# A routed feed-forward stage: tokens grouped by expert through HBM, one expert's weights per block of rows

**Profiler page.** The page is one execution under the profiler, slowest core; times in us unless marked ns, Lnnn a source line. Parts: engine busy times, 40 slices in busy tenths (PEclk is TensorE's granted clock), DMA queues, the critical chain, the costliest instruction groups (busy, mean ns, idle before and its releaser), DMA issues.

```text
span 2413.0 us, 43219 instructions
## 1 busy us (share of the span) xinstructions
PE 2038.3 (84%) x13587; PEld 1398.4 (58%) x13714; DVE 1629.4 (68%) x4305; ACT 1030.9 (43%) x3213; POOL 1.2 (0%) x5
## 2 busy tenths in 40 slices
PE   6777888978888886756679999779999999799997
PEld 2113444444444443543368888657777776688886
DVE  6997899699969994457857777635555556324242
ACT  3442444344433441217756667335555555113132
POOL 0000000000000000000000000000000000000000
PEclk8678878987797987557879999899999999899998
DMA  4221111111101111004000000000000000000000
GB/s 169 61 52 36 31 48 44 37 44 43 44 19 44 44 44 49 13 24 165 0 1 1 1 0 0 1 5 5 5 6 5 5 5 1 1 5 9 4 9 9
DMA packets 29329, 65.64 MB, mean 27 GB/s; under 512 B 3036, under 2 KB 9564, under 8 KB 27816
## 3 DMA queue, kind: packets, MB, share of 16 engines
q1 hardware_dynamic: 29224, 64.41, 8.9%
HBM read 59.94 MB, written 2.36 MB: 26 GB/s over the span
## 4 chain that ended last, share of the span: by engine, by line
PE 60%; DVE 22%; issue 11%; ACT 5%; DVEq 1%; DMA 1%; SPq 0%; ACTq 0%
PE gbank L1636 22%; PE ybank L1722 10%; PE ybank L1636 8%; DVE scan_out L1162 5%; PE ybank L1972 4%; PE cbank L1701 3%; PE ybank L1885 3%; DVE scan_out L1148 2%; PE cbank L1982 2%; PE cbank L1897 2%; PE gbank L1910 2%; DVE gs L1120 1%; ACT s_cur L653 1%; DVE a_e L1377 1%; PE gbank L1911 1%
## 5 line engine op out<-in xcount | busy, mean ns | idle before, releaser
L1722 PE MATMUL ybank<-scan_out,ident 128*128 128x512 f32 x512 | 388.4, 850 | 118.4 <-DVE scan_out L1162 118.4
L1701 PEld LDWEIGHTS cbank<-gs,a_part 128*128 128x128 bf16 x5120 | 196.8, 102 | 215.6 <-issue 147.8
L1148 DVE TENSOR_TENSOR_SCAN scan_out<-abar,dbx 128x520 f32<-128x520 f32 x256 | 316.8, 1237 | 4.4 <-ACT abar L638 2.3
L1701 PE MATMUL cbank<-gs,a_part 128*128 128x8 f16 x5120 | 203.4, 168 | 41.4 <-DVE gs L1135 22.7
L1636 PE MATMUL ybank<-m_xmT,w 128*128 128x256 f32 x1024 | 231.5, 381 | 1.0 <-issue 1.0
L1722 PEld LDWEIGHTS ybank<-scan_out,ident 128*128 128x128 f32 x512 | 99.7, 243 | 211.9 <-DVE scan_out L1162 211.6
L653 ACT ACTIVATE s_cur<-cbank 128x16 f32<-128x16 f32 x256 | 46.9, 183 | 385.9 <-PE cbank L1701 385.9
L1636 PEld LDWEIGHTS ybank<-m_xmT,w 128*128 128x128 f32 x1024 | 190.7, 191 | 29.6 <-issue 1.3
L638 ACT ACTIVATE abar<-ee,a_coef 128x512 f32<-128x512 f32 x256 | 184.8, 722 | 11.4 <-issue 7.1
L1162 DVE TENSOR_TENSOR scan_out<-scan_out,bc 128x512 f32<-128x512 f32 x256 | 175.6, 686 | 0.0
L1124 DVE TENSOR_TENSOR dbx<-um,bc 128x512 f32<-128x512 f32 x256 | 174.3, 681 | 0.6 <-DVE pparts L1238 0.3
(11 more groups left out here) (266 smaller groups left out, 3740.1 us busy)
## 6 DMA issues: line engine op xcount, KB each, us to landing
bc<-bcd SPq DMA_DIRECT2D x64, 512.0 KB, 4.8
w<-in_w SPq DMA_DIRECT2D x1, 4096.0 KB
xTc<-in_xT SPq DMA_DIRECT2D x4, 512.0 KB, 4.6
ctxT<-in_ctxT SPq DMA_DIRECT2D x1, 2048.0 KB, 13.7
xtk<-in_x_tok SPq DMA_DIRECT2D x4, 512.0 KB, 9.6
x_tok<-x2c SPq DMA_DIRECT2D x32, 64.0 KB, 2.0
w_xkv<-in_w_xkv SPq DMA_DIRECT2D x1, 2048.0 KB, 12.1
w_o<-in_w_o SPq DMA_DIRECT2D x2, 1024.0 KB, 13.1
```

The lines of the kernel that those rows point to most:

```text
L1148: dve.tensor_tensor_scan(hh[:, u % 2].rearrange("p b t -> p (b t)"), abar[:, u % 2].rearrange("p b t -> p (b t)"), dbx[:, u % 2].rearrange ...
L1701: ins = pe.matmul(cbank[u % 2][:, m * B:(m + 1) * B], a_parts[a][:, k, m * P:(m + 1) * P], gs2[:, g, k * B:(k + 1) * B], start=False, stop ...
L1722: pe.matmul(ybank[d][:, :], ident[:, :], hc[:, u % 2, :], start=False, stop=True, skip_group_check=True).then_inc(hc_used, 1)
```

**Old kernel.**

| What | Value |
|---|---|
| Time, median of 3 (range) | 2422.09 us (2418.55 to 2425.24) |
| Span of the profiled execution | 2413.0 us |
| Last stage in the trace | about 2061 to 2413 us |
| One batch there, first hidden product to the next batch's | 39.7 us |
| TensorE busy, 2110 to 2350 us, per 40 us | 39.3 us, granted clock 1.00 |
| VectorE and ScalarE busy, the same, per 40 us | 13.2 to 14.7 and 9.5 to 10.4 us |
| TensorE busy, 2060 to 2110 us | 35.7 us, granted clock 0.83 |

**Reference program.**

```python
logits = x @ W_router                          # (2048, 4)
expert_idx = argmax(logits, axis=-1)           # one of 4 experts
h = einsum('th,ehi->tei', x, W1) + b1          # 256 -> 1024 for every expert
h = gelu(h, approximate=False)
intermediate = einsum('te,tei->ti', one_hot(expert_idx), h)
y = intermediate @ Wo + bo + x                 # Wo is shared, 1024 -> 256
y = layer_norm(y, ln_gamma, ln_beta)           # eps 1e-12
out = layernorm(x + y)
```

**Patch.** The last stage first routes all 16 tiles of 128 tokens. The rank of a token within its expert comes from two products with 0/1 matrices and scans, and a table tells which expert and which rows each of 11 blocks has. GpSimd scatters the tokens, and then their numbers, into scratch memory in HBM (9.2 MB, filled with zeros earlier). Then 11 blocks of 256 rows run. Each loads one expert's 1 MB of weights, its rows, its bias and its token numbers from HBM on the sync queue, and its results are scattered to the output by token number. The bias goes into ScalarE's GELU, which so runs once for each 128 hidden features.

```diff
+NBLK = T // S + NE - 1          # 11
+NROWS = ((NE - 1) * BLKS + NBLK) * S
 # sync engine
-            sp.dma_start(w_1[:, :, :], dr["w_1"]).then_inc(in_b3, 16)
+            sp.dma_start(blank, zeros[...].broadcast_to([P, NROWS // P, D])).then_inc(filled, 16)
+            sp.dma_start(id_dram..., nowhere[:, :].bitcast(U32)).then_inc(filled, 16)
...
+            sp.wait_ge(m_tab, 1)
+            for i in range(NBLK):
+                if i >= 3:
+                    sp.wait_ge(m_out, i - 2)
+                if i >= 2:
+                    sp.wait_ge(m_hid, 4 * (i - 1))
+                expert = sp.value_load(blk_tab[0:1, 0, i:i + 1], min_val=0, max_val=NE - 1)
+                block_at = sp.value_load(blk_tab[0:1, 1, i:i + 1], min_val=0, max_val=NROWS // S - 1)
+                sp.dma_start(w_1[:, KD * (i % 2):KD * (i % 2) + KD, :], dr["w_1"][:, bass.ds(expert * KD, KD), :]).then_inc(m_w1[i % 2], 16)
+                if i == 0:
+                    sp.wait_ge(m_sent, 16 * NTILE)
+                sp.dma_start(w["xs"][:, i % 3], blocks[bass.ds(block_at, 1)].rearrange("o p h d -> (o p) h d")).then_inc(m_x[i % 3], 16)
+                sp.dma_start(w["b1"][:, i % 3, :], dr["b_1"][bass.ds(expert, 1), :].rearrange("o (m p) -> p (o m)", p=P),
+                             allow_slow_non_contiguous=True).then_inc(m_x[i % 3], 16)
+                if i == 0:
+                    sp.wait_ge(m_id_sent, 16 * NTILE)
+                sp.dma_start(w["ids"][:, i, :], id_blocks[...]...).then_inc(m_ids[i % 3], 16)
 # ScalarE
+            def m_root(n):
+                act.preload_act_table_set("natural_log_exp_and_others")
+                act.wait_ge(m_lnu, n + 1)
+                own.did(act.activation(l2b[:, :], lub[:, :], ACT.Ln))
+                own.wait()
+                act.activation(lrb[:, :], l2b[:, :], ACT.Exp, scale=-0.5).then_inc(m_lnr, 1)
+                act.preload_act_table_set("gelu_and_others")
...
+            for i in range(NBLK + 1):
+                if i < NBLK:
+                    act.wait_ge(m_xt, i + 1)
...
+                    act.activation(w["xsT"][:, i % 2]..., banks[4][:, :], ACT.Copy).then_inc(m_xsT, 1)
+                    act.wait_ge(m_x[i % 3], 32 * (i // 3 + 1))
+                for m in range(4):
+                    if i < NBLK:
+                        act.wait_ge(m_hid, 4 * i + m + 1)
...
+                        for a in range(2):
+                            f = 2 * m + a
+                            ins = act.activation(w["hT"][:, i % 2, f, :], banks[m][:, a * S:(a + 1) * S], ACT.Gelu,
+                                                 bias=w["b1"][:, i % 3, f:f + 1])
+                        ins.then_inc(m_gel, 1)
+                    if i and m % 2:
+                        m_root(2 * (i - 1) + m // 2)
 # VectorE, per block (after about 30 small operations that route and rank all tokens)
+            for i in range(NBLK):
+                dve.wait_ge(m_prod, i + 1)
+                ... + bo_ffn from bank 7; dve.sem_inc(m_added, 1); + xs
+                m_norm_start(1e-12); m_norm_end(2 * i, y); * lng; + lnb; + xs
+                m_norm_start(1e-5); m_norm_end(2 * i + 1, o); dve.sem_inc(m_out, 1)
 # GpSimd
+            for i in range(NTILE):
+                pool.indirect_dma_start(xs_dram, to, x_tok[:, i, :], None).then_inc(m_sent, 16)
+            for i in range(NTILE):
+                pool.indirect_dma_start(id_dram, to, tok_id[:, i:i + 1], None).then_inc(m_id_sent, 16)
+            for i in range(NBLK):
+                pool.wait_ge(m_ids[i % 3], 16 * (i // 3 + 1))
+                pool.wait_ge(m_out, i + 1)
+                for h in range(2):
+                    pool.indirect_dma_start(rows_out, to, w["o"][:, i % 3, h, :], None, bounds_check=T - 1, ...)
 # TensorE
+            def m_turn(i):
+                pe.wait_ge(m_x[i % 3], 32 * (i // 3 + 1))
+                if i == 0: ...
+                else:
+                    pe.wait_ge(m_xsT, i)
+                ... 4 transposes of xs to banks[4] -> m_xt
+            def m_hidden(i, m):
+                if m == 0:
+                    pe.wait_ge(m_xsT, i + 1)
+                    pe.wait_ge(m_w1[i % 2], 16 * (i // 2 + 1))
+                if i:
+                    pe.wait_ge(m_gel, 4 * (i - 1) + m + 1)
+                ... 4 products, K = 256 of one expert -> m_hid
+            def m_project(i):
+                pe.wait_ge(m_gel, 4 * (i + 1))
+                if i:
+                    pe.wait_ge(m_added, i)
+                ... 16 products -> banks[7], m_prod
+            m_turn(0)
+            for i in range(NBLK):
+                m_hidden(i, 0)
+                m_hidden(i, 1)
+                if i + 1 < NBLK:
+                    m_turn(i + 1)
+                if i:
+                    m_project(i - 1)
+                m_hidden(i, 2)
+                m_hidden(i, 3)
+            m_project(NBLK - 1)
```

More of the change, by code:

```diff
@@ L9 @@
 FP16 = mybir.dt.float16
+U32 = mybir.dt.uint32
+I32 = mybir.dt.int32
 ALU = mybir.AluOpType
@@ L34 @@
 GSC = 1024.0
+NTILE = T // P
+NBLK = T // S + NE - 1
+BLKS = T // S
+NROWS = ((NE - 1) * BLKS + NBLK) * S
+NOWHERE = 1 << 20
 COLS = {}
@@ L260, in build_program @@
         w_1 = sb("w_1", [P, NE * KD, F])
+        tok_id = sb("tok_id", [P, NTILE], U32)
+        pos_u = sb("pos_u", [P, NTILE], U32)
+        nowhere = sb("nowhere", [P, NROWS // P], I32)
+        zeros = sb("zeros", [P, D])
+        blk_tab = sb("blk_tab", [P, 2, NBLK], I32)
         w_raw = w_1[:, 2:8, :].rearrange("p (a k) n -> p a (k n)", a=3)
@@ L280, in build_program @@
         wg_q, wu_q, wd_q = (f_b[n] for n in ("wg_q", "wu_q", "wd_q"))
[L281 to L285, removed]
+        m_b = work(lambda w: dict(xT=w("m_xT", [P, 2, KD, S]), lg=w("m_lg", [P, NTILE, NE]), mx=w("m_mx", [P, 2, NTILE]),
+                                  oh=w("m_oh", [P, NTILE, NE], BF16), tri=w("m_tri", [P, P], BF16), oneb=w("m_oneb", [P, P], BF16),
+                                  tot=w("m_tot", [P, NE, NTILE]), inc=w("m_inc", [P, NE, NTILE]), rank=w("m_rank", [P, NE, NTILE]),
+                                  keep=w("m_keep", [P, NE, NTILE]), base=w("m_base", [P, NE, NTILE]), posf=w("m_posf", [P, NTILE]),
+                                  quo=w("m_quo", [P, NE, BLKS]), more=w("m_more", [P, NE, BLKS]), nb=w("m_nb", [P, 4, NE]),
+                                  num=w("m_num", [P, NE - 1, NBLK]), past=w("m_past", [P, 2, NE - 1, NBLK]), tabf=w("m_tabf", [P, 2, NBLK]),
+                                  xs=w("m_xs", [P, 3, 2, D]), ids=w("m_ids", [P, NBLK, 2], U32), b1=w("m_b1", [P, 3, NF]),
+                                  xsT=w("m_xsT", [P, 2, KD, S]), hT=w("m_hT", [P, 2, NF, S]),
+                                  y=w("m_y", [P, 2, D]), o=w("m_o", [P, 3, 2, D])))
+        xs_dram = nc.dram_tensor("xs_dram", [NROWS, D], F32, kind="Internal").ap()
+        id_dram = nc.dram_tensor("id_dram", [NROWS, 1], U32, kind="Internal").ap()
         ybank = [ps(f"ybank{d}", [P, 512]) for d in range(4)]
@@ L368, in build_program @@
         x_norm = sem("x_norm")
-        m_xs = sem("m_xs")
-        m_oh = sem("m_oh")
-        m_bias = sem("m_bias")
+        x_done = sem("x_done")
+        filled = sem("filled")
+        lg_xT = [sem(f"lg_xT{j}") for j in range(2)]
+        lg_seen = [sem(f"lg_seen{j}") for j in range(2)]
+        lg_done = sem("lg_done")
+        m_oh = sem("m_oh")
+        m_rank = sem("m_rank")
+        m_pos = sem("m_pos")
+        m_tab = sem("m_tab")
+        m_sent = sem("m_sent")
+        m_id_sent = sem("m_id_sent")
+        m_w1 = [sem(f"m_w1{j}") for j in range(2)]
+        m_x = [sem(f"m_x{j}") for j in range(3)]
+        m_ids = [sem(f"m_ids{j}") for j in range(3)]
+        m_xt = sem("m_xt")
+        m_xsT = sem("m_xsT")
+        m_hid = sem("m_hid")
+        m_gel = sem("m_gel")
+        m_prod = sem("m_prod")
+        m_added = sem("m_added")
+        m_resid = sem("m_resid")
+        m_lnu = sem("m_lnu")
+        m_lnr = sem("m_lnr")
         m_out = sem("m_out")
-        stored = sem("stored")
+        stored = [sem(f"stored{j}") for j in range(3)]
         uses = [("xz", 0, m) for m in range(4)] + [("xd", 0, 0)] + [("dt", 0, m) for m in range(4)]
@@ L468, in build_program @@
             [("out", B - 1, 7)]))
[L469 to L473, removed]
         steps_of = lambda *body: [(key, b + d) for b in range(B) for key, d in body if 0 <= b + d < B]
         norms = Order(0, steps_of(("f", -1)) + [("f", B - 1), ("a0", 0)] + steps_of(("a0", 1), ("a1", -1))
-                      + [("a1", B - 1), ("x0", 0)] + steps_of(("x0", 1), ("x1", -1)) + [("x1", B - 1)]
-                      + steps_of(("m0", -1), ("m1", -1)) + [("m0", B - 1), ("m1", B - 1)])
+                      + [("a1", B - 1), ("x0", 0)] + steps_of(("x0", 1), ("x1", -1)) + [("x1", B - 1)])
         W8 = D * F // P // (NS // 2)
@@ L550, in _ @@
             sp.dma_start(w_r[:, :, :], dr["w_r"]).then_inc(in_b3, 16)
+            sp.wait_ge(w_ready, 1)
             sp.wait_ge(pool_set, 1)
```

(266 more changed lines are left out.)

44 lines of the change are left out of this document (21 added, 23 removed).

**After the run.** New time over old: 1.0106, so slower.

| What | Before | After |
|---|---|---|
| Time, median | 2420.32 us | 2446.62 us |
| Ratio, 95% interval | | 1.0106 (1.0088 to 1.0124) |
| Span of the profiled execution | 2413.0 us | 2443.7 us |
| TensorE busy in the whole span | 2038.3 us | 1939.7 us |
| Last stage, from its input ready to the end | 347 us | 375 us |

TensorE is busy for 99 us less, and the kernel takes 26 us more. The chain of waits of this trace stops at the last scatter, so the stage is read by stretches. The columns are the stretch, its length, the busy time (and instructions) of TensorE, its weight loads, VectorE, ScalarE and GpSimd, the granted clock, the share of the DMA engines and GB/s. The first three rows are the head of the stage, the next ones steady blocks, the last one the end.

A forecast was written before the change was run, and what follows sets the result against it. TensorE bounded the old last stage; the new order binds the engines in a loop of about 30 us. First projection near 2163, eight loops to 2403, last blocks 37, tail 18: span near 2460, time 2470 us, range 2405 to 2550.

The forecast's parts named there:

- both chains: Steady blocks: ScalarE's copy behind the second root, about 11 us after the projection; the turn's load issued only after results three blocks back.
- The loop: Steady blocks, projection to projection: 23 us by ScalarE's late copy, about 30 us with the late load and slow clock.
- the size of the load: Next block's weights, rows and bias: 9 to 10 us to landing, so the turn starts near 20.5 us instead of 15.
- slow clock: TensorE idle for some 7 us a loop: clock falls in such gaps, 34 hidden instructions taking 8.81 us instead of 7.1.
- The strongest way to the other side: Steady blocks: loads land before the turn asks, loop 23 us, time 2405 us; any faster outcome had chance 0.14.
- The head: Stage start, hidden by nothing: logits and ranks about 25 us plus scatters; first projection ends about 100 us in, near 2163.
- 32 scatters: Head of the stage: issued one by one on GpSimd, estimated above 1 us each, priced by no row.
- the end: After the eight loops, at 2403: last two blocks 37 us, tail and scatter 18 us.

**Why the prediction was right in direction, and where its sum was off.**

The change cut TensorE's work in the last stage, and the kernel still went from 2420.32 to 2446.62 us (1.0106, 1.0088 to 1.0124). 2470 us had been forecast, with a range of 2405 to 2550.

*The main cause.* A block of 256 rows needs 14.25 us of TensorE, and took 26.0 us. Two chains held it. In ScalarE's program the copy of the next block's turned rows stood behind the second inverse root of the block before, so TensorE waited 7.2 us for it and ran its next hidden products partly at the lower clock (6.1 us instead of 3.6). And the load for the block three places on waited for the finished results of a block, and landed 18.5 us after the projection. With the copy moved ahead of the roots alone the kernel took 2452.68 us, with the loads a block earlier alone 2427.25 us, with both 2338.5 us, 0.966 of before. So of the 106 us of span between the changed kernel and the one with both, 94 lie in eight loops of 26.0 instead of 14.25 us and 10 in the last two blocks. The prediction had named both chains, and had the waits in their right order; that part held.

*The loop was forecast at 30 us.* The step that was off is the size of the load: 9 to 10 us from the finished results to landing. It was 8.3 us (1.4 to the issue, 6.9 to the bias): the rows landed 0.7 us behind the weights and the bias, in single elements, 0.7 us behind the rows. The turn began at 18.5 us, not 20.5, and after the wait before it (1.2 to 2.4 us) the projection ran at the full clock, in 7.07 us, where the forecast had a slow clock in its 30 us. Four us in eight loops make 32 us too much.

*The strongest way to the other side* was given as a loop of 23 us and a time of 2405 us, if the loads landed in time. Run with earlier loads, the loop was 24.0 us and the time 2427.25 us, 1.0031 of before: the mechanism was right, but in the trace the first projection ended 9 us later and the eight loops took 8 us more than that sum had it.

*The head was forecast to end its first projection near 2163 us; it did at 2177.6.* Two of these 15 us lie ahead of the stage, whose input was ready at 2068.3 us instead of 2066.2 before. The forecast had 32 scatters at above 1 us each, an estimate that no row of the kernel before showed; they cost GpSimd 1.26 us each. What was missed is that transfers beside the 16 scatters of 4-byte token numbers are slow: the first block's bias landed after 18.7 us instead of about 5, and the sync queue stood 30 us waiting for the end of all these scatters before it issued the next block's loads. With these scatters started later alone the kernel took 2434.37 us: the first projection ended some 30 us earlier, but the scatters then met the fourth block's load, whose turn waited 18 us. In the kernel with both loop edits the same took off another 20 us, 2318.67 us. So 12 to 20 of the head's 109 us were order and contention that a change of order gets back.

The two errors had opposite signs: 32 us too much in the loop and 15 us too little in the head, with 3 us too little at the end, left the span 14 us too high. The rest of the 23 us is rounding and 10 us put on the span to get the time, where it was 3. That the forecast came within 23 us owes something to this luck; the direction does not, since with the loop at its measured 26 us the same sum gives 2438 us, still above 2420.

What stays of the head in the best of these kernels (logits and ranks 25 us, mostly at the lower clock, row scatters 20 us, a load) was not cut further, and how much of it could be hidden was not tried.

**What to carry to other kernels.**

When a change takes work off the busiest engine, draw the chain from one block's result to the next block's start through every engine's program order, and count how many blocks ahead each buffer lets a load be issued. Where two chains end close together, removing one shows little or nothing: try both before the change is given up, as here, where +6 and -19 us alone became -108 us together.

Price a stage that must finish routing before its first product as a serial head, and keep transfers of a few bytes out of the way of the loads that start the loop.

**What the runs showed of the hardware.**

One indirect scatter of 128 rows occupied GpSimd for 0.96 us with 0.30 us to the next, whether a row had 1 KB or 4 bytes. The rows landed 2.4 us after issue, the 4-byte numbers after 13.8 us (medians of 16). The Trainium skill, "DMA: Bandwidth & Descriptors", section "Anatomy of one DMA — SWDGE (gpsimd) path", fits 2.0 us plus the bytes at 436 GB/s; the estimate by it is 2.3 us for 128 KB, and the trace agrees with 2.4, but for 512 bytes in 128 pieces it would be 2.0 us, where 13.8 was measured, and the measurement decides. The same page, section "Specifications", says that transfers under 512 bytes become a read-modify-write; no run here shows whether that is what slowed the loads beside them.

A load beside these scatters took 19.5 us instead of 5.5 for 1 MB, though the packets of GpSimd's queue had no more than 2.7% of the engines' time. In the changed kernel the scatters of results landed 5.4 to 6.1 us after issue beside a block's load, and 2.1 to 2.4 us after it in the last three blocks, with no load beside them.

TensorE was granted 0.50 of full speed, 1.2 GHz, while it stood through the scatters, and after 7.2 us of idle in each steady block 16 hidden instructions took about 6.1 us instead of 3.6 (granted 0.50 from 2266.4 to 2271.4 us). Behind the waits of 1.2 to 2.4 us in these blocks the projection took 7.07 us, at 1.00.
